# Self-attention scores as one fp32r product over stacked high and low halves

### What does this kernel compute?

```python
# first part: cross-attention, heads of width 16
x = x + tanh(g_xattn[0]) * attention(layernorm(x), ctx, ctx)
# second part, on hs = layernorm(x)
Q = (hs @ q_w + q_b).reshape(B, S, H, HD).transpose(0, 2, 1, 3)
K = (hs @ k_w + k_b).reshape(B, S, H, KPH).transpose(0, 2, 1, 3)     # KPH = 8
V = (hs @ v_w + v_b).reshape(B, S, H, KPH).transpose(0, 2, 1, 3)
scores = einsum('bhsd,bhtd->bhst', Q[..., :KPH], K) / sqrt(KPH)
ao = einsum('bhst,bhtv->bhsv', softmax(scores), V)
mla_out = concat(ao, zeros) @ o_w + o_b
probs = softmax(mla_out @ router_w + router_b)    # then 2 of 8 experts for each token
```

### Which lines change?

The 8 rows of a head become 24 of its band: queries as low, high, high and keys as high, low, high halves, where "high" is the value rounded to fp32r and "low" the rest, so that one fp32r product over 24 rows gives the three partial sums; the row of the maximum moves from 8 to 24 and is rounded to fp32r, and the maxima leave that row out. ScalarE writes the high halves, and a new word of VectorE, ql, the low ones. Queries and keys share one buffer. The zeroed row of the cross queries is copied from a spare row of zeros. The bias of the values has one buffer for both kinds, and SyncE waits for the last of the cross values (val) before it loads the self kind's constants. Cut:

```diff
 SELF_ORDER = orders(   # VectorE's part; ql stands likewise in FIRST_SELF_ORDER and in both of LAST_CROSS_ORDER
-    "maxe2 xTl maxe3 maxe4 te maxe5 wl maxe6 oe maxe7 stats firste0 xn firste1 ve",
+    "maxe2 xTl maxe3 ql maxe4 te maxe5 wl maxe6 oe maxe7 stats firste0 xn firste1 ve",
...
-    counts.update(max=R, maxe=R, sc=R, exp=R, free=U, ave=U, qd=16 * (5 if cross else 9), nd=16 * 4)
+    counts["qh"] = 0 if cross else 1
+    counts.update(max=R, maxe=R, sc=R, exp=R, free=U, ave=U, qd=16 * (5 if cross else 16), nd=16 * 4)
...
-            bv = {k.tag: tb(k.tag + "bv", [P, 256]) for k in (CROSS, SELF)}
+            bv_both = tb("bv", [P, 256])
+            bv = {k.tag: bv_both for k in (CROSS, SELF)}
...
-            zeros = tb("zeros", [P, D])
-            qk = tb("qk", [P, 2, S])
+            halves = tb("qk", [P, 4, S], F32R)
+            qk = halves[:, 1:3, :].bitcast(F32)
             def head_buffers(n):
-                return tb(f"q{n}", [P, NC, S]), tb(f"k{n}", [P, NC, S]), tb(f"v{n}", [P, TPB, H, BAND])
+                w = tb(f"qk{n}", [P, NC, 2, S])
+                return w[:, :, 0, :], w[:, :, 1, :], tb(f"v{n}", [P, TPB, H, BAND]), w
...
-                return k[i % 3][band(g), c, :]
+                return k[i % 3][band(g), c, :].bitcast(F32R)
...
+                def ql(f):
+                    after(dve, "qh", upto("qh", f + 1))
+                    after(dve, "qd", upto("qd", f))
+                    for u in range(2):
+                        ins = dve.scalar_tensor_tensor(halves[:, 3 * u, :], qk_ps[:, u, :], bqk["b_"][:, u:u + 1], qk[:, 1 - u, :],
+                                                       ALU.add, ALU.subtract)
+                    ins.then_inc(s["qe"], 1)
...
+                    cross = kind_of(f).cross
                     for u in range(2):
-                        ins = act.activation(qk[:, u, :], qk_ps[:, u, :], ACT.Identity, bias=bqk[kind_of(f).tag][:, u:u + 1])
-                    ins.then_inc(s["qe"], 1)
+                        high = qk[:, u, :] if cross else halves[:, 2 - u, :]
+                        ins = act.activation(high, qk_ps[:, u, :], ACT.Identity, bias=bqk[kind_of(f).tag][:, u:u + 1])
+                    ins.then_inc(s["qe" if cross else "qh"], 1)
...
                         else:
-                            sp.dma_start(q[f % 3][head, :, :], qk[g * n:(g + 1) * n, 0, :]).then_inc(s["qd"], 16)
-                            sp.dma_start(k[f % 3][head, :, :], qk[g * n:(g + 1) * n, 1, :]).then_inc(s["qd"], 16)
-                    sp.dma_start(q[f % 3][hd::BAND, :, :], zeros[0:G, :].unsqueeze(1).to_broadcast([G, NC, S]))\
-                        .then_inc(s["qd"], 16)
+                            own = slice(g * n, (g + 1) * n)
+                            for part in range(2):
+                                rows = slice(g * BAND + part * hd, g * BAND + (part + 1) * hd)
+                                pair = halves[own, 2 * part:2 * part + 2, :].rearrange("p u s -> p (u s)").bitcast(F32)
+                                sp.dma_start(both_qk[f % 3][rows, :, :, :].rearrange("r c u s -> r c (u s)"), pair)\
+                                    .then_inc(s["qd"], 16)
+                            high = slice(g * BAND + 2 * hd, g * BAND + 3 * hd)
+                            sp.dma_start(q[f % 3][high, :, :], halves[own, 2, :].bitcast(F32)).then_inc(s["qd"], 16)
+                            sp.dma_start(k[f % 3][high, :, :], halves[own, 1, :].bitcast(F32)).then_inc(s["qd"], 16)
+                    if kf.cross:
+                        sp.dma_start(q[f % 3][hd::BAND, :, :], q[f % 3][BAND - 1::BAND, :, :]).then_inc(s["qd"], 16)
...
                             ins = pe.matmul(bank(g, 512, k.NK)[:, n * S:(n + 1) * S],
-                                            keys(i, c, g)[:, kc * P:kc * P + k.NK], q[i % 3][band(g), c, :],
+                                            keys(i, c, g)[:, kc * P:kc * P + k.NK], queries(i, c, g),
                                             start=True, stop=True)
...
-                            ins = pe.matmul(bank(MX + j)[:, o * w:(o + 1) * w], q[f % 3][band(g), c, tt * P:(tt + 1) * P],
-                                            keys(f, c, g), start=True, stop=True)
+                            ins = pe.matmul(bank(MX + j)[:, o * w:(o + 1) * w], without_max(f, queries(f, c, g))[:, tt * P:(tt + 1) * P],
+                                            without_max(f, keys(f, c, g)), start=True, stop=True)
...
                     sp.dma_start(raw[2][:, 0:512], t["b_wv"].rearrange("(k p) n -> p k n", p=P)).then_inc(s["wb"], 16)
+                    sp.wait_ge(s["val"], 4)
                     for dst2, name2 in ((bv, "bv"), (bo, "bo")):
                         sp.dma_start(dst2["b_"][:, :], t["b_" + name2].partition_broadcast(P)).then_inc(s["cb"], 16)
                     sp.dma_start(wo["b_"][:, :, :], t["b_wo"].rearrange("(k p) n -> p k n", p=P)).then_inc(s["cb"], 16)
```

More of the change, by code:

```diff
@@ L32 @@
 AHEAD = {w: n for n, words in {
-    3: "stats rstd xn whq wlq ct cth ctl", 2: "xT xTh xTl qk qe qd v ve first firste whk wlk kp ked kea whv wlv", 1: "max maxe mT mTe nd va val tanh", 0: "sc ex pv ave w zc",
+    3: "stats rstd xn whq wlq ct cth ctl", 2: "xT xTh xTl qk qe ql qd v ve first firste whk wlk kp ked kea whv wlv", 1: "max maxe mT mTe nd va val tanh", 0: "sc ex pv ave w zc",
     -1: "zl zd zs zn ze zu zy zo zq zw zr zp zt zk zv zm at te aoT aoTh o oe rows moT moTh lg lge wh", -2: "wl gap gae gat gai"}.items() for w in words.split()}
-SELF_ONLY = "v ve rows moT moTh lg lge".split()
+SELF_ONLY = "ql v ve rows moT moTh lg lge".split()
 EARLY_E = 6
@@ L54 @@
     2: orders("at sc0 max1 xT sc1 max2 qk sc2 max3 pv0 aoT mT sc3 o pv1 v first0 first1",
-              "te maxe1 xTl maxe2 stats maxe3 wl xn oe ve firste0 firste1",
+              "te maxe1 xTl maxe2 stats maxe3 ql wl xn oe ve firste0 firste1",
               "ex0 xTh ex1 qe wh ex2 ave0 aoTh mTe ex3 ave1"),
     1: orders("at sc0 max2 xT sc1 max3 qk sc2 max4 pv0 aoT sc3 max5 pv1 max6 max7 o v mT first0 first1",
-              "te maxe2 xTl maxe3 wl maxe4 stats maxe5 xn maxe6 maxe7 oe ve firste0 firste1",
+              "te maxe2 xTl maxe3 ql wl maxe4 stats maxe5 xn maxe6 maxe7 oe ve firste0 firste1",
               "ex0 xTh ex1 qe wh ex2 ave0 aoTh ex3 ave1 mTe")}
@@ L248, in attention @@
                 zbuf.update(wv=over("z_wv", [P, KD, INNER]), vv=over("z_vv", [P, INNER]))
-            q, k, v = (list(bufs) for bufs in zip(own, second, head_buffers(2)))
+            q, k, v, both_qk = (list(bufs) for bufs in zip(own, second, head_buffers(2)))
             negmax = tb("negmax", [P, TPB, H])
@@ L298, in keys, with queries, without_max, max_row @@
                     return kk[band(g), c, SC * i:SC * (i + 1)]
-                return k[i % 3][band(g), c, :]
+                return k[i % 3][band(g), c, :].bitcast(F32R)
+            def queries(i, c, g):
+                if kind_of(i).cross:
+                    return q[i % 3][band(g), c, :]
+                return q[i % 3][band(g), c, :].bitcast(F32R)
+            def without_max(i, a):
+                return a if kind_of(i).cross else a[0:3 * SELF.hd, :]
+            def max_row(i):
+                return CROSS.hd if kind_of(i).cross else 3 * SELF.hd
             def values(i, kc, h):
@@ L521, in dve_steps @@
                 return {"wlq": lows(None, "wq"), "wlk": lows("wq", "wk"), "wlv": lows("wk", "wv"), "ctl": ctl, "ked": ked, "val": val,
-                        "stats": stats_, "xn": xn_, "xTl": xTl, "ve": ve, "maxe": maxe, "firste": maxe, **late_words(dve, "DVE"), "te": te, "oe": oe, "wl": wl, "gap": gap, "gat": gat,
+                        "stats": stats_, "xn": xn_, "xTl": xTl, "ql": ql, "ve": ve, "maxe": maxe, "firste": maxe, **late_words(dve, "DVE"), "te": te, "oe": oe, "wl": wl, "gap": gap, "gat": gat,
                         "gai": gai}
@@ L543, in mTe @@
                     after(act, "nd", upto("nd", f))
-                    act.activation(nm[:, :], mT_ps, ACT.Copy).then_inc(s["mTe"], 1)
+                    act.activation(nm[:, :] if kind_of(f).cross else nm[:, :].bitcast(F32R), mT_ps, ACT.Copy).then_inc(s["mTe"], 1)
                 def ex(i, r):
@@ L637, in qd @@
                         else:
-                            sp.dma_start(q[f % 3][head, :, :], qk[g * n:(g + 1) * n, 0, :]).then_inc(s["qd"], 16)
-                            sp.dma_start(k[f % 3][head, :, :], qk[g * n:(g + 1) * n, 1, :]).then_inc(s["qd"], 16)
-                    sp.dma_start(q[f % 3][hd::BAND, :, :], zeros[0:G, :].unsqueeze(1).to_broadcast([G, NC, S]))\
-                        .then_inc(s["qd"], 16)
+                            own = slice(g * n, (g + 1) * n)
[9 more added lines that the diff above has]
+                        sp.dma_start(q[f % 3][hd::BAND, :, :], q[f % 3][BAND - 1::BAND, :, :]).then_inc(s["qd"], 16)
                 def nd(f):
                     after(sp, "mTe", upto("mTe", f + 1))
-                    hd = kind_of(f).hd
```

(6 more changed lines are left out.)

### What does the profiler show before the change?

The page is one execution under the profiler, slowest core; times in us unless marked ns, Lnnn a source line. Parts: engine busy times, 40 slices in busy tenths (PEclk is TensorE's granted clock), DMA queues, the critical chain, the costliest instruction groups (busy, mean ns, idle before and its releaser), DMA issues. The chain is left out here.

```text
span 1033.8 us, 18374 instructions
## 1 busy us (share of the span) xinstructions
PE 914.8 (88%) x6296; PEld 683.6 (66%) x6296; DVE 645.4 (62%) x1538; ACT 398.7 (39%) x722; POOL 220.5 (21%) x261
## 2 busy tenths in 40 slices
PE   5899999889999998825999995899999999999995
PEld 4766666556666664424777774366788888787872
DVE  4433445655666542475555554788888887887876
ACT  3134445334555534322554542233223433423432
POOL 4041000000000001104222211555532523222200
PEclk9768999889999978967999998899999999999996
DMA  8201111101111111041222222911100001010000
GB/s 231 77 14 43 55 33 43 33 12 35 52 43 43 44 62 65 5 153 50 69 68 68 67 57 90 340 53 41 42 31 11 23 19 31 8 45 1 11 11 21
DMA packets 50384, 56.94 MB, mean 55 GB/s; under 512 B 15590, under 2 KB 41494, under 8 KB 50166
## 3 DMA queue, kind: packets, MB, share of 16 engines
q1 hardware_dynamic: 46885, 46.46, 14.3%
q0 software_dynamic: 3408, 9.31, 3.2%
HBM read 39.58 MB, written 11.40 MB: 49 GB/s over the span
## 5 line engine op out<-in xcount | busy, mean ns | idle before, releaser
L413 DVE TENSOR_REDUCE at_negmax<-ps 128x4 f32<-128x1024 f32 (+1 forms) x96 | 104.1, 1084 | 130.1 <-PE ps L748 129.4
L551 ACT ACTIVATE a_pt<-ps 128x1024 f32<-128x1024 f32 (+1 forms) x96 | 97.7, 1020 | 84.8 <-PE ps L732 84.7
L748 PE MATMUL ps<-at_k,at_q 32*128 32x256 f32 x512 | 78.0, 424 | 5.3 <-DVE at_negmax L413 5.3
L732 PE MATMUL ps<-at_q,at_k 32*128 32x256 f32 x512 | 76.0, 426 | 0.0
L620 POOL TENSOR_TENSOR rstd<-var,minus_half 128x2 f32<-128x2 f32 x16 | 11.2, 699 | 298.4 <-DVE var L372 298.4
L1214 ACT ACTIVATE e_g<-ps,e_b 128x128 f32<-128x128 f32 x156 | 44.6, 368 | 70.6 <-PE ps L1159 70.6
L1168 PE MATMUL ps<-moe_w,e_gTh 128*128 x312 | 61.0, 294 | 11.7 <-DVE e_gTl L1251 11.6
L1669 POOL TENSOR_TENSOR c_qrn<-c_qss,minus_half 128x8 f32<-128x8 f32 x32 | 53.0, 1667 | 74.3 <-DVE c_qss L1770 74.2
L1168 PEld LDWEIGHTS ps<-moe_w,e_gTh 128*128 128x128 f32 x312 | 47.9, 188 | 28.5 <-issue 28.5
L1131 POOL DMA_INDIRECT e_xs<-mo_rows,e_ids x39 | 39.0, 1000 | 119.1 <-PE ps L1140 101.0
L732 PEld LDWEIGHTS ps<-at_q,at_k 32*128 32x128 f32 x512 | 46.0, 197 | 20.1 <-issue 16.8
(11 more groups left out here) (322 smaller groups left out, 2065.7 us busy)
## 6 DMA issues: line engine op xcount, KB each, us to landing
moe_raw<-in_moe_w SPq DMA_DIRECT2D x16, 512.0 KB, 3.9
y_slots<-e_ys SPq DMA_DIRECT2D x39, 128.0 KB, 1.7
at_q<-at_qk SPq DMA_DIRECT2D x32, 64.0 KB
mo_rows<-a_tmp SPq DMA_DIRECT2D x8, 256.0 KB, 2.1
c_w<-in_l_w SPq DMA_DIRECT2D x2, 1024.0 KB, 13.4
c_mT<-m_rows SPq DMA_DIRECT2D x16, 128.0 KB, 3.0
out<-x SPq DMA_DIRECT2D x16, 128.0 KB, 1.7
x<-in_x SPq DMA_DIRECT2D x1, 1536.0 KB, 10.1
```

What stands on the lines that cost most here:

```text
L413: dve.tensor_reduce(dst, src, X, ALU.max, negate=True).then_inc(s["maxe"], 1)
L551: act.activation(pt[0:k.NK, r % PT, :, :], ps[0:k.NK, b:b + 2, :], ACT.Exp, scale=float(k.hd) ** -0.5)\
L732: ins = pe.matmul(bank(g, 512, k.NK)[:, n * S:(n + 1) * S], keys(i, c, g)[:, kc * P:kc * P + k.NK], q[i % 3][band(g), c, :], start=True, s ...
L748: ins = pe.matmul(bank(MX + j)[:, o * w:(o + 1) * w], q[f % 3][band(g), c, tt * P:(tt + 1) * P], keys(f, c, g), start=True, stop=True)
```

### How fast was the old version?

| | |
|---|---|
| time, median of 3 (lowest to highest) | 1043.2 us (1041.29 to 1049.86) |
| profiled execution: own time, span | 1035.51 us, 1033.8 us |
| TensorE busy, weight loads, granted clock | 914.8 us (88%), 683.6 us, 0.928 |
| VectorE, ScalarE, GpSimd busy | 645.4, 398.7, 220.5 us |
| self-attention's maxima on TensorE (L748, 512 instructions) | 78.0 us, mean 424 ns |
| self-attention's scores on TensorE (L732, 512 instructions) | 76.0 us, mean 426 ns |
| scores: first and last start, cross | 47.4 to 196.3 us |
| scores: first and last start, self | 216.2 to 426.3 us |

### What happened to the run time?

The edit cost 2.3% of the run time.

The kernel became slower: 1067.2 us median (1063.11 to 1068.27, 4 runs) against 1042.2 us (1040.01 to 1049.86, 4 runs) before; the ratio is 1.023, 95% interval 1.017 to 1.029. The profiled execution took 1063.11 us, its span is 1061.4 us.

A forecast was written before the change was run, and what follows sets the result against it. TensorE was taken as the limit in self-attention, busy 23.86 of 24 us. Start +11, hand-over +7 and last sequences -7 sum to +11 us, plus about 4 us for a lower clock: 1058 us, range 1038 to 1078 us.

The forecast's parts named there:

- The start: Kernel start: thirteen late small loads hold SyncE about 7.5 us, so first maxima are issued at about 55, not 43.63: +11 us.
- The hand-over from cross to self: The two cross sequences that feed the first self ones have no slack for the longer transfer chain: estimated +7 us.
- Six steady sequences: Self-attention: about 2.5 us saved outside the transfer chain against 2.2 us of new wait per sequence: nearly nothing for six.
- Clock: TensorE at a lower clock in the new gaps: about 4 us added to the sum.
- The last sequences: The last two sequences issue no such transfers of head rows and save about 7 us.

### Why was the prediction right, and where it was off?

The kernel was forecast slower, 1058 us in a range of 1038 to 1078, and took 1067.2 us. The direction was right, and so were the reasons given for it, the late start and the hand-over; the sum was 9 us short of the time, mostly by one term; against its own base of 1043.2 us it forecast +15 where +25.0 was measured.

- **Main cause.** What feeds the new product (sixteen transfers of head rows for each sequence in place of nine, low halves from VectorE, constants loaded late) costs more than the product saves. In the traces the stretch up to the last self score grew by 27.2 us: 11.4 before the first cross score, 8.1 up to the first self score, 0.7 up to the next transfers, 13.1 over five self-attention periods, less 6.1 behind them. With the low halves and half of the transfers left out the same kernel took 1021.0 us, 46 us less than 1067.2 us and below the 1040.2 us before; with only the product put back to fp32 it took 1086.5 us.
- **The start, forecast +11 us.** Thirteen small loads of constants went behind the fourth value eviction on the queue that also carries the first maxima; they hold it for 6.0 us (forecast 7.5), after it has stood until that eviction is done. It was 11.4 us in the trace, and with twelve of the loads issued early again the time fell by 12.3 us, to 1054.9 us.
- **The hand-over from cross to self, forecast +7 us.** It is 8.1 us up to the first self score, and 7.0 us of them lie between ScalarE's pass over the first self projection and the first self maximum: 10.1 us before, 17.1 us after. The trace splits them: 2.6 us until the first transfer goes out, which now waits for the low halves, and 4.4 us from there to the maximum, which waits 3.3 us for sixteen transfers. With half of the transfers left out it was 13.7 us, with the low halves left out 14.4 us, with both left out 10.3 us. The estimate had its place right; it was given without a working, so that its size fits is in part luck.
- **Six steady sequences, forecast "nearly nothing": the term that was mis-sized.** Each was to lose 2.2 us up to the first maximum of the sequence two ahead, which waits for its transfers, and to save 2.5 us in the steps outside that chain. They lost 2.6 us each, 13.1 us over five. The wait came as forecast: from the end of a projection to that maximum it took 13.0 us before and 15.3 to 15.9 us after. The saving did not come: from the maximum to the end of the next projection it took 12.1 us before, and 11.5 to 13.3 us after, 12.2 us on average. The new product did relieve TensorE by up to 7 us (24.86 us busy in 25 us before; 17.9 us in a period at full clock with half of the transfers left out, with or without the low halves), and in these two periods the steps outside the chain took 10.2 us. But in the changed kernel the clock granted to TensorE falls to half in each period, and the work grows with it: at a mean clock of 0.75 it takes 23.7 us.
- **Where the clock falls.** In three of the five periods it falls behind a gap that the prediction had not seen: VectorE's low halves hold the PSUM bank of the projections, TensorE stands still for 1.2 to 1.4 us, and about 10 us at half clock follow. The prediction had priced the low halves only as 1.0 us of delay to the transfers, and had not looked for who else waits for that bank. In another period the clock stayed full behind the gap, the maximum stood for the transfers for 3.51 us, and the clock fell behind that. The first of the five follows the hand-over, with the clock low from its start.
- **Two limits of one length.** The transfers, and the gap with the low clock behind it, hold the first maximum for nearly the same time; either alone gives a period of about 27 us. With the low halves left out, or the gap filled with products, the clock stayed full behind the gap, and the first maximum waited 3.5 us for the sixteen transfers; the time was 1065.8 and 1073.4 us. With half of the transfers left out the gap and the low clock held four of five periods at 26 to 27 us, and the time was 1047.3 us. Only with both the low halves and half of the transfers left out were all periods at 21 to 25 us.
- **Clock, forecast about 4 us in all.** Too little: one period at 0.75 holds 5.8 us more of TensorE's busy time than one at full clock (23.7 less 17.9). Part of that is hidden, since the transfers would have held the maximum anyway; the part behind the maximum is not, and there the 12.2 us for 10.2 us at full clock make about 10 us over five periods, by this estimate.
- **The last sequences, forecast -7 us.** From the last self transfers to the last self score it was 77.4 us before and 71.2 us after, 6.1 us less.

### What carries over to other kernels?

When an engine that is the limit is relieved, list everything that waits for the data of the new form: the issues on the queue (sixteen at 0.71 us are a chain of 11.4 us in a period of 25), and every reader of a shared PSUM bank, with who waits for that bank next. Removing one of two limits of nearly equal length shows only part of what they cost: half of the transfers gave back 19.9 us, the low halves 1.4 us, both together 46 us. Take both away in one experiment before either is acquitted. The Trainium skill ("Trainium Kernel Development and Optimization", Key Constraints) says that issuing transfers from several engines saves the issue time of the sequencer and nothing else; issue time is what this chain is made of, but no run here moved issues to another engine.

### What was not expected of the hardware?

- A stand of 1.44 us of TensorE was followed by about 10 us at half clock, but not always. Behind a gap of 1.15 to 1.5 us the clock fell to half within 4 us in ten of fifteen periods (five each of the changed kernel, of that with early constants and of that with eight transfers). With the gap shortened to about 0.5 us, or filled, it was so in none of fifteen. What decides it in a single period was not found.
- Putting three products without use into the gap (1.56 us) kept the clock full behind it, and the kernel was still 6 us slower, as the next limit and a later fall of the clock took the gain.
- The same load of TensorE, 184 instructions in a period, was 17.9 us of busy time at a clock of 1.00 and 23.7 us at 0.75.
